# A three-layer graph network on 100,000 nodes: the first attention pass of layer one moved into the dense stage, and the normalising of y moved beside the first scatter stage

### What does this kernel compute?

```python
# block L0: three attention layers with self loops
for m in range(3):
    h = x @ Ws[m]; s = h @ a_src[m]; d = h @ a_dst[m]
    e = leaky_relu(s[src] + d[dst], 0.2)        # with a loop edge for every node
    alpha = softmax of e over the edges that share dst
    x = x + sigmoid(segment_sum(alpha * h[src], dst) + bias[m])
# block L1: three GIN layers, with edge attributes (16 wide)
    ee = edge_attr @ enc_w + enc_b
    agg = segment_sum(x[dst_of_edge] joined with ee, src_of_edge)   # layer 0 adds, layers 1 and 2 concatenate
    h = relu(batchnorm(agg @ w1 + b1)) @ w2 + b2
# outside
h = relu(layernorm(x));  x = x + L0(h);  h = relu(layernorm(x));  x = x + L1(h)
```

### What was edited?

- The first pass of layer one (49 rounds after the dense stage) is gone. Its gathers are cut into 98 units, one beside each dense pair, three units of drain behind: even units gather rows of sources, odd ones rows of dst, both from the input x. Each unit takes its own layernorm and relu on the gathered rows, then the products.
- `xh_d` is no longer stored. The dense stage stores y alone (`y_d`), and no longer normalises it.
- Rows of y are read back, normalised and stored in `gd_d` beside the first scatter stage, four tiles in a round. The rows that the scatter stage gathers come in edge order from `gc_d`, stored by the second pass of layer three, whose scatter is now 128 instead of 256 floats wide and no longer waits for the normalising.
- Zeros for `agg_d` of layer 0 go beside the first passes of layers two and three (one accumulator each), those of layer 1 beside the first scatter stage, those of layer 2 beside the adds of the second.
- Layer one's score per node in edge order goes through the same chain of small steps between engines that layers two and three had.

```diff
 # GpSimd, dense stage
-            def a_pair(p, q, n, first, last):
-                c = 2 if first else 4 * p
-                if not last:
-                    for k in range(2):
-                        a_rstd(c + k + 1, k, 0)
-                if not first:
-                    for k in range(2):
-                        a_rstd(c + 2 * (not last) + k + 1, k, 2 - q)
...
+            def u_gather(unit, lo, hi):
+                h, t, i, s, n = unit
+                if lo == 0:
+                    if not isinstance(h, int) or h > 3:
+                        pool.wait_ge(u_sp[t][s], 16 * n)
+                        pool.wait_ge(q_d, h - 3)
+                    pool.wait_ge(q_gi, h + 1)
...
+                for u in range(lo, hi):
+                    to = bXs[:, s, u, :] if t == 0 else bXd[:, s, u, 0:C]
+                    pool.indirect_dma_start(to, None, x,
+                                            bass.IndirectOffsetOnAxis(ap=bGI[:, s, t, u:u + 1], axis=0),
+                                            bounds_check=n_last, oob_is_err=False).then_inc(u_g[t][s], 16)
+            def a_pair(p, q, n, unit):
+                first, last = pair_ends(p)
+                u_gather(unit(0), 0, 2)
                 if not last:
+                    a_rstd(p + 1)
+                u_gather(unit(0), 2, 5)
+                if unit(1):
+                    u_rstd(unit(1))
+                u_gather(unit(0), 5, U)
 # VectorE, dense stage
-                if not first:
-                    v.wait_ge(a_y, 2 * p)
-                    a_stats(aYG, 2 - q, 1 - q, 2 * p + (not last))
+                if unit(1):
+                    unit_stats(unit(1))
...
+                if unit(3):
+                    unit_dots(unit(3))
+            def unit_dots(unit):
...
+                for u in range(U):
+                    if t == 0:
+                        ins = v.tensor_tensor_reduce(bTL[:, u, :], bXs[:, s, u, :], vs0, 1.0, 0.0, ALU.mult, ALU.add,
+                                                     bDT[:, 0, u:u + 1])
+                    else:
+                        v.tensor_tensor_reduce(bNE[:, u, :], bXd[:, s, u, C:2 * C], vd0, 1.0, 0.0, ALU.mult, ALU.add,
+                                               bDT[:, 1, u:u + 1])
+                        ins = v.tensor_tensor_reduce(bSW[:, u, :], bXd[:, s, u, C:2 * C], vs0, 1.0, 0.0, ALU.mult, ALU.add,
+                                                     bDT[:, 2, u:u + 1])
 # ScalarE, dense stage
-                    if m < 2 and not (isinstance(p, int) and p < 2):
-                        normed_y(q, 4 * p - 2, m)
+                    if m < 2 and unit(2):
+                        unit_normed(unit(2), m * U // 2, (m + 1) * U // 2)
 # first passes
-                b_rounds(pool, p1_gather)
+                    b_rounds(pool, p1_gather)              # under "if m:"
-                    for b in range(2):
-                        for t in range(each):
-                            zero_tile(m, b, i * each + t)
+                    for t in range(each):
+                        zero_tile(0, m - 1, i * each + t)
 # second pass of layer three
+                    if inside(i - 2) and m == M - 1:
+                        sp.wait_ge(p_nn, U * (i - 1))
+                        sp.dma_start(by_round(gc_d, i - 2), bOs[s][:, :, C:2 * C]).then_inc(l_st[s], 16)
...
-                                                bOs[s][:, u, 0:wid], None, bounds_check=n_last,
+                                                bOs[s][:, u, 0:C], None, bounds_check=n_last,
 # first scatter stage, transfers
             with sp.Fori(1, R - 1) as i:
                 sp.wait_ge(d_acc, U * i)
                 attr_round(i)
+                g_store(i - 1)
+                g_load(i)
+                layer_zeros(1, i)
 # first scatter stage, VectorE and ScalarE
+                        if past(i - 1):
+                            g_scale(i - 1, step)           # reciprocal, one correction step, shift: five small ops
...
+                        g_stats(i, step)                   # 16 bn_stats, 16 bn_aggr on rows of y
...
+                        if m == 0 and u < 4 and past(r - 1):
+                            g_rows(r - 1, u)               # relu of four blocks of 128 x 128
 # adds of the second scatter stage, transfers
                         sp.dma_start(message_slot(s), message_rows(i)).then_inc(f_ld[s], 16)
+                        if m == 1:
+                            layer_zeros(2, i)
 # stages over all tiles
-                    own = pick(yg_d)[:, :, C:2 * C] if m == 0 else pick([None, g1_d, g2_d][m])
-                    sp.dma_start(eG[:, k, :, :], own).then_inc(e_in[k], 16)
+                    sp.dma_start(eG[:, k, :, :], pick([gd_d, g1_d, g2_d][m])).then_inc(e_in[k], 16)
...
-                    sp.dma_start(eY[:, k, :, :], tile_of(t)(yg_d)[:, :, 0:C]).then_inc(e_yi[k], 16)
+                    sp.dma_start(eY[:, k, :, :], tile_of(t)(y_d)).then_inc(e_yi[k], 16)
```

More of the change, by code:

```diff
@@ L200, in gnn_program @@
[L200 to L204, removed]
-        NA = NT // 2
-        def a_rounds(engine, a_pair, end):
-            for p in range(3):
[L210 to L215, removed]
+        aBS = sb("aBS", [P, 2, J, 6])
@@ new lines, in gnn_program @@
+        uBS = sb("uBS", [P, 2, U, 6])
+        uMV = sb("uMV", [P, 2, U, 2])
+        uVE = sb("uVE", [P, U])
+        uRS = sb("uRS", [P, 2, U])
+        uNM = sb("uNM", [P, 2, U])
+        q_g, q_sp = sems("q_g", 2), sems("q_sp", 2)
+        u_g = [q_g, sems("u_gd", 2)]
+        u_sp = [q_sp, sems("u_sd", 2)]
+        q_gi, q_dt, q_d = sem("q_gi"), sem("q_dt"), sem("q_d")
+        u_bs, u_mv, u_rs, u_nm, u_h = [
+            sem(n) for n in ["u_bs", "u_mv", "u_rs", "u_nm", "u_h"]]
+        NA = NT // 2
@@ new lines, in unit_of, with a_rounds @@
+        def unit_of(p, k, j, back):
+            h = j - back
+            if k is None:
+                return (p - back, h % 2, h // 2, (h // 2) % 2, h // 4) if 0 <= p - back < NA else None
+            return (p - back, h % 2, 2 * k + h // 2, (h // 2) % 2, k + h // 4)
+        def a_rounds(engine, a_pair):
+            for p in range(3):
+                a_pair(p, p % 2, p // 2, lambda back, p=p: unit_of(p, None, p, back))
+            with engine.Fori(0, KA_) as k:
+                for j in range(3, 7):
+                    a_pair(4 * k + j, j % 2, 2 * k + j // 2, lambda back, k=k, j=j: unit_of(4 * k + j, k, j, back))
+            for p in range(3 + 4 * KA_, NA):
+                a_pair(p, p % 2, p // 2, lambda back, p=p: unit_of(p, None, p, back))
@@ L218, in gnn_program, with a_drain, pair_ends @@
+        def a_drain(u_pair):
+            for p in range(NA, NA + 3):
+                u_pair(lambda back, p=p: unit_of(p, None, p, back))
+        def pair_ends(p):
+            return isinstance(p, int) and p == 0, isinstance(p, int) and p == NA - 1
         bXs = sb("bXs", [P, 2, U, C])
@@ L476, in _, with u_pair @@
                 sp.dma_start(EPS[g * EA:(g + 1) * EA, :, :], EPP[:, q, :, :]).then_inc(s_eps, 16)
[L477 to L480, removed]
+            a_rounds(sp, a_pair)
+            y_out(NA - 1, 1)
+            def u_pair(unit):
+                if unit(2):
+                    rows_out(unit(2))
+            a_drain(u_pair)
             with sp.Fori(0, R) as i:
@@ L574, in attr_round, with g_load, g_store, layer_zeros @@
                              ).then_inc(d_at, 16 * U)
+            def g_load(i):
+                for t in range(4):
+                    sp.dma_start(aX[:, t, :, :], tile_of(4 * i + t)(y_d)).then_inc(g_in, 16)
+            def g_store(i):
+                for t in range(4):
+                    if isinstance(i, int) and 4 * i + t >= N // TN:
+                        sp.wait_ge(g_st, 16 * (4 * i + t))
+                    sp.wait_ge(g_n, 4 * J * i + J * (t + 1))
+                    sp.sem_inc(s_gate, 1)
+                    sp.dma_start(tile_of(4 * i + t)(gd_d), aYG[:, t, :, 0:C]).then_inc(g_st, 16)
+            def layer_zeros(m, i):
+                for b in range(2):
+                    for t in range(each):
+                        zero_tile(m, b, i * each + t)
+            def zeros_left(m):
+                for b in range(2):
+                    for t in range(each * R, NT + 1):
+                        zero_tile(m, b, t)
             sp.wait_ge(s_dclr, 1)
             attr_round(0)
+            g_load(0)
+            layer_zeros(1, 0)
             with sp.Fori(1, R - 1) as i:
@@ L681, in _ @@
             pool.memset(IDX[:, :, :], 0).then_inc(s_pool, 1)
-            for s in a_sh + a_s1 + a_s2 + a_xc + a_sy + e_se + e_st:
+            for s in [a_s1, a_s2] + a_sy:
+                pool.sem_inc(s, 32)
+            for s in e_se + e_st:
                 pool.sem_inc(s, 16)
@@ L724, in _ @@
[L724 to L736 removed]
+            n_last = pool.to_reg(N - 1)
@@ new lines, in _, with a_rstd @@
+            edge_last = pool.to_reg(R * P * U - 1)
+            def a_rstd(p):
```

(120 more changed lines are left out.)

415 lines of the change are left out of this document (215 added, 200 removed).

### What does the profiler show before the change?

One profiled execution on the slowest core, in us unless ns is written; L12 is line 12 of the kernel. 1 busy time (PEld: TensorE's weight loads), 2 busy tenths in 40 slices (PEclk: granted clock), 3 DMA queues, 4 the chain that ended last, 5 costly groups with the idle time before them and its releaser, 6 DMA issues.

```text
span 13222.7 us, 165920 instructions
## 1 busy us (share of the span) xinstructions
PE 6805.4 (51%) x35028; PEld 5020.9 (38%) x35028; DVE 5117.0 (39%) x21443; ACT 3990.4 (30%) x8589; POOL 6568.4 (50%) x6253
## 2 busy tenths in 40 slices
PE   6777200077205730355322247777445888444888
PEld 3333100066205630355322235555333555333666
DVE  6777422366315641455322234443112333111444
ACT  7999300033102310233200024443112444111443
POOL 3444566544664566444677743233665333665000
PEclk9999655588657865677555568888556999555999
DMA  6777666644574457533233345565445777444998
GB/s 219 264 262 264 220 237 237 227 126 125 194 261 158 129 174 257 179 119 121 67 45 45 45 117 201 202 202 189 60 58 128 240 234 236 83 58 88 272 268 256
DMA packets 2128228, 2270.53 MB, mean 172 GB/s; under 512 B 234960, under 2 KB 1554869, under 8 KB 2121824
## 3 DMA queue, kind: packets, MB, share of 16 engines
q1 hardware_dynamic: 1798266, 1848.65, 42.2%
q0 software_dynamic: 321440, 418.37, 15.0%
q10 hardware_dynamic: 8390, 2.21, 0.1%
HBM read 1067.73 MB, written 1222.73 MB: 173 GB/s over the span
## 4 chain that ended last, share of the span: by engine, by line
DMA 14%; issue 11%; PE 8%; another core or an unknown queue 5%; POOL 4%; DVE 4%; SPq 3%; POOLq 1%; DVEq 0%; ACT 0%; ACTq 0%
DMA agg_d<-dO,fOI 10%; PE ps L1290 5%; DMA bXd<-agg_d 3%; POOL bO L810 2%; POOL agg_d L801 2%; PE ps L1267 2%; SPq L595 1%; DVE aO L1809 1%; PE ps L1277 1%; DVE bXd L1782 1%; PE ps L1265 1%; SPq L593 1%; DVE eE L1803 1%; SPq L602 0%
## 5 line engine op out<-in xcount | busy, mean ns | idle before, releaser
L862 POOL DMA_INDIRECT bXs<-x_d,fGI x784 | 798.6, 1019 | 1494.8 <-DMA x_d<-aH 1279.9
L801 POOL DMA_INDIRECT agg_d<-dO,fOI x784 | 1212.1, 1546 | 530.9 <-ACT dO L982 296.9
L1290 PE MATMUL ps<-W,aT 128*128 128x128 f32 x9408 | 1206.4, 291 | 22.8 <-ACT aS L999 15.6
L1277 PE MATMUL ps<-aS,W1X 128*128 128x512 f32 x2352 | 1207.4, 594 | 5.4 <-DMA eET<-eaT_d 5.2
L1290 PEld LDWEIGHTS ps<-W,aT 128*128 128x128 f32 x9408 | 1181.7, 208 | 39.7 <-ACT aS L999 25.9
L982 ACT COPY dO<-ps 128x128 f32<-128x128 f32 (+1 forms) x1176 | 318.2, 271 | 2733.7 <-DMA agg_d<-dO,fOI 1526.6
L1817 DVE TENSOR_TENSOR aH<-ps,B 128x512 f32<-128x512 f32 x588 | 406.4, 692 | 1848.1 <-PE ps L1290 1151.8
L1246 PE MATMUL ps<-bO,bNE 128*128 128x128 f32 x1568 | 568.9, 473 | 1021.5 <-ACT dO L982 1010.0
L1005 ACT ACTIVATE aT<-ps,BNT,BNS 128x512 f32<-128x512 f32 x1176 | 882.4, 774 | 609.2 <-PE ps L1278 574.7
L747 POOL DMA_INDIRECT bXs<-x_d,bGI x784 | 784.3, 1000 | 392.8 <-issue 247.7
L1246 PEld LDWEIGHTS ps<-bO,bNE 128*128 128x128 f32 x1568 | 382.5, 305 | 1198.1 <-issue 912.2
(11 more groups left out here) (260 smaller groups left out, 17793.7 us busy)
## 6 DMA issues: line engine op xcount, KB each, us to landing
agg_d<-zeros SPq DMA_DIRECT2D x788, 256.0 KB
bXd<-agg_d SPq DMA_DIRECT2D x784, 256.0 KB
agg_d<-zeros SPq DMA_DIRECT2D x394, 290.0 KB
bXd<-agg_d SPq DMA_DIRECT2D x392, 290.0 KB
x_d<-aO SPq DMA_DIRECT2D x392, 256.0 KB, 2.1
yg_d<-aYG SPq DMA_DIRECT2D x196, 512.0 KB, 3.1
aX<-yg_d SPq DMA_DIRECT2D x392, 256.0 KB, 4.2
x_d<-aH SPq DMA_DIRECT2D x392, 256.0 KB
```

What stands on the lines that cost most here:

```text
L801: pool.indirect_dma_start(agg_d[m][u % 2], bass.IndirectOffsetOnAxis(ap=index, axis=0), dO[:, u, 0:AW[m]], None, bounds_check=agg_last, oo ...
L862: pool.indirect_dma_start(fX[:, s, u, 0:C], None, gin_in[m], bass.IndirectOffsetOnAxis(ap=fGI[:, s, u:u + 1], axis=0), bounds_check=n_last ...
L1277: pe.matmul(z, W1X[:, m, h * P:(h + 1) * P], eHT[:, k, :], start=True, stop=False)
L1290: mm = pe.matmul(ps[6 + k][:, j * P:(j + 1) * P], eZ[:, k, h, j * P:(j + 1) * P], W2[:, m, h, :], start=(h == 0), stop=(h == 1))
```

### How long did it take before?

| | before |
|---|---|
| median of 3 runs | 13333.38 us (13315.89 to 13337.69) |
| the profiled execution | 13224.56 us, span 13222.7 us |
| TensorE matmul busy | 6805.4 us (51%) |
| VectorE busy | 5117.0 us (39%) |
| ScalarE busy | 3990.4 us (30%) |
| GpSimd busy | 6568.4 us (50%) |
| DMA | 2270.53 MB, mean 172 GB/s |

### What was predicted before the run?

ScalarE was taken to pace the dense stage, GpSimd the first scatter stage. Terms -1,180 + 200 + 60 - 200 + 120 + 60 - 90 = -1,030, rounded to -1,000, gave 12,340 us, range 12,050 to 12,680.

### What happened to the run time?

Change in run time: -3.6%.

The changed kernel takes 12,856.4 us (median of 4 runs, 12,837.2 to 12,859.2) against 13,330.5 us before: ratio 0.964, 95% interval 0.9629 to 0.9651. That is 474 us less; 990 us less was forecast, and 12,856 lies above the range. The two profiled executions, 13,222.7 and 12,853.1 us, are 370 us apart: that of the kernel before was 106 us quicker than its median.

What follows compares the result with a forecast made beforehand.

Steps and rivals of the forecast that it cites:

- The first pass falls away: Layer one's first pass behind the dense stage: its 1,180 us go, with 60 us added for drain and score chain.
- A dense pair goes from 14 to 16 us: Dense stage: three engines near the limit, tied by semaphores, overlap imperfectly; about 14 us a pair becomes 16, +200 us.
- The first scatter stage pays 120 us for transfers: First scatter stage: 4 MB a round of zeros and y fit beside GpSimd's work; slower landing of adds costs +120 us.
- The first passes of layers two and three gain 200 us from fewer zeros: Those passes: 1.2 instead of 2 MB of zeros a round, 12 us a round becomes 10, -200 us for both.
- The second scatter stage loses 60 us: Second scatter stage: slower landing of the adds costs an estimated +60 us.
- The narrower scatter of layer three and y in one piece give 90 us: Layer three's scatter and the last stage, where DMA is at 0.88: together an estimated -90 us.
- The way to the other side, 13,500 us: Gathers delay the dense pair's normalising, 23 us a pair (+880); adds wait in both scatter stages (+500); no chance given.

### Why the forecast had the sign and not the size

The main cause of the measured outcome, 474 us less (370 us between the two profiles, from which the stages below come): the first pass of layer one, 1,113 us net of its remainders, left the serial path and 259 us of waiting left the second pass of layer three, but the work that moved was put into the in-order queues of VectorE and GpSimd at places where other work waits behind it. That took 504 us in the dense stage and 404 us in the first scatter stage; 325 and 315 us of these came back when only the order on VectorE was mended there, with all the work kept.

- **The first pass falls away: right.** The forecast took off 1,180 us and added 60 for drain and score chain. Between the last dense pair and the first scatter of layer one 1,234 us became 121, that is 1,113 less against 1,120.
- **A dense pair goes from 14 to 16 us: the step that failed most, 504 us instead of 200.** It added up the busy time of each engine (some 13 us for each of three) and set 16 us a pair, 2 us more than before, for imperfect overlap. In the order as written the engines waited for each other in a closed loop: VectorE waited 3.8 us a pair for a small rsqrt that stood behind three gathers on GpSimd, and 1.4 us for a tile of x whose load was let go only by y, behind that wait and the products; a pair took 19.4 us. With y taken first, then the products, and the waiting shift last, a pair took 16.1 us with the same work. With the rsqrt moved ahead of the gathers instead, 17.4 us. With that and half of the gathers left out, 17.2 us, so in that order the number of gathers was not it; with that and three quarters of the products left out, 16.0 us. So the work can be done in the 16 us of the forecast, in an order that overlaps; the step missed that this one does not. That the number fits so well is luck: the step counted a gather as 1.0 us of GpSimd and left out the 0.3 us that pass ahead of each, and with y first GpSimd's own turn is 15.3 us a pair, not 12.5. How much of what is left over the 14.2 us of before is GpSimd's turn, how much the granted clock (1.00 before, 0.83 after, 0.91 with y first) and how much VectorE's added work was not tried.
- **The first scatter stage pays 120 us for transfers: 404 us instead, and 315 of them from another cause.** The forecast looked at the 4 MB a round of new transfers beside adds that might land later. The adds cost GpSimd 1.57 us as before, and with the zeros, half of these transfers, taken out of the stage it took 1,697 us instead of 1,703. What it had not looked at was VectorE's order: statistics of y, waiting up to 21 us for their load, stood ahead of the indices for GpSimd's next gathers, and GpSimd, which sets this stage, idled 6.1 us a round. With the statistics behind the indices the stage took 1,388 us, 89 more than before the change, near the 120 that were set for all. Whether the transfers make these 89 us stays open: GpSimd there waits longer for adds to land (50.9 us in 1,100, against 15.5 in 1,000 before), but no run took the transfers out in that order.
- **The first passes of layers two and three gain 200 us from fewer zeros: wrong, 27 us.** A DMA share of 0.70 was read as a limit, and eight gathers were taken to need 8 us. GpSimd issues them 1.3 us apart there, 10.4 us of a round of 11.9, and 1.2 instead of 2 MB of zeros left the gathers as they were and the round at 11.6 to 11.7. In six other traces that leave these passes as they are, each took 561 to 569 us, so the gain is 46 us at most. With 3.2 MB of zeros a round, more than before the change, and DMA busy 0.96, the passes took 594 and 603 us, 19 and 34 more than in the changed kernel.
- **The second scatter stage loses 60 us: right in kind, under-sized, 116 us.** Moving its zeros away gave 112 back. The Trainium skill, in "DMA: Bandwidth & Descriptors", section "Issuing engines are not separate DMA queues", says that transfers started by any engine run on the same 16 DMA engines and interleave; the trace agrees, since zeros issued by SyncE lengthened a chain of adds issued by GpSimd from 868 to 984 us.
- **The narrower scatter of layer three and y in one piece give 90 us: under-sized, 289 us.** The last stage gave 30. The second pass of layer three gave 259, and not by narrower rows: with the scatter again behind the normalising and a round later, but rows of 128 floats kept, the pass took 1,015 us instead of 739 (998 before the change). Two buffers of rows were held until the scatter had landed, and that scatter came a round later than it had to.
- **The way to the other side, 13,500 us: not taken, though parts of it came.** It had gathers that delay the dense pair's own normalising until a pair takes 23 us, and 500 us of waiting adds in both scatter stages. What stood behind gathers was the normalising of the gathered unit, and a pair took 19.4 us. Both scatter stages together lost 520 us, but that this is so near 500 is luck: 315 of them came from the order on VectorE.

### What carries over to other kernels?

When work is moved beside a stage, do not price it by each engine's busy time alone: walk one round through the in-order queues, and look for a step that waits for another engine and has something urgent behind it. Put what releases others (the next load, the next gather's indices, the next pair's first sum) ahead of what waits. Count for an engine that issues gathers the distance from one to the next (1.3 us here), not its busy time (1.0 us). A DMA share of 0.7 beside such an engine was no limit here: at 0.96 the passes took 3 to 6% longer. And look for buffers that wait for a late scatter: here that wait cost 276 us, and rows of half the bytes gave nothing.

### What did the runs show of the hardware?

A small step of GpSimd was stretched where it ran beside VectorE's sums of two tiles. With the unit's normalising ahead of the gathers, the 128 x 8 step that takes 0.26 us on average in the changed kernel took 0.83 us on average: 97 of the 98 overlapped a sum and took 0.45 to 1.23 us, where 91 of the 98 of the changed kernel ran beside none and took 0.24 to 0.27 us. From that run's timeline:

```profile
608.53 1.28 DVE L1569 TENSOR_TENSOR aT<-aT,aS 128x512 f32<-128x512 f32 x2
608.76 1.15 POOL L794 TENSOR_SCALAR uVE<-uMV 128x8 f32<-128x8 f32 x1 [2.76 <-DVE uMV L1534]
```

It ends at 609.91, just behind VectorE's sums at 609.81. The Trainium skill, in "GPSIMD Engine Reference", section "Specifications", names contention for SBUF between GpSimd and VectorE instructions with two SBUF inputs; the trace of these sums agrees (both inputs, aT and aS, lie in SBUF). Beside the short products, which also read two SBUF tiles, the same step took only 0.28 us, with y first on VectorE. The stretching, 0.57 us a pair, may be part of why moving that step gave 2.0 us a pair and not the 3 to 4 expected, since it was moved beside these sums; that was not tried.
